# Score loops of two attention stages: value products issued two heads at a time in two column groups, with four probability buffers

**Profile.** The page is one execution under the profiler, slowest core; times in us unless marked ns, Lnnn a source line. Parts: engine busy times, 40 slices in busy tenths (PEclk is TensorE's granted clock), DMA queues, the critical chain, the costliest instruction groups (busy, mean ns, idle before and its releaser), DMA issues. The chain is left out here.

```text
span 3439.2 us, 36342 instructions
## 1 busy us (share of the span) xinstructions
PE 1824.9 (53%) x8937; PEld 1200.7 (35%) x8937; DVE 2088.5 (61%) x5729; ACT 822.9 (24%) x1954; POOL 603.8 (18%) x674
## 2 busy tenths in 40 slices
PE   4454995666337988322672223223222785198860
PEld 4432652443125654122441222122122432166650
DVE  6964663233785653413237999999998126455652
ACT  1123442323102323100431111111111441033320
POOL 0001221121331000145010000000000003761506
PEclk9996997877558999666886556665665887599985
DMA  5516433111007630324108000000000110254432
GB/s 199 191 63 114 101 75 111 39 41 46 30 17 122 131 79 21 107 59 82 38 21 295 24 0 0 0 0 0 0 0 0 37 54 25 64 154 124 134 97 58
DMA packets 287677, 236.89 MB, mean 69 GB/s; under 512 B 71483, under 2 KB 264152, under 8 KB 285198
## 3 DMA queue, kind: packets, MB, share of 16 engines
q1 hardware_dynamic: 234254, 184.06, 18.2%
q10 hardware_dynamic: 39424, 24.41, 3.6%
q0 software_dynamic: 13824, 26.43, 3.1%
HBM read 145.14 MB, written 83.23 MB: 66 GB/s over the span
## 5 line engine op out<-in xcount | busy, mean ns | idle before, releaser
L1048 PE MATMUL a_pO<-a_prob,a_vrow 96*32 96x192 f32 x1024 | 215.3, 334 | 3.7 <-ACT a_prob L1116 3.6
L1157 DVE TENSOR_REDUCE a_peak<-a_pS 96x2 f32<-96x384 f32 x256 | 131.1, 550 | 114.1 <-PE a_pS L1007 58.2
L2015 PE MATMUL f3b_up<-f_w_up,f3b_xt 128*128 x540 | 180.8, 417 | 35.4 <-DVE f3b_xt L2068 28.3
L1116 ACT ACTIVATE a_prob<-a_pT 96x384 f32<-96x384 f32 x256 | 122.3, 485 | 186.8 <-PE a_pT L1037 177.1
L3607 POOL TENSOR_TENSOR hT<-f_y,hT 128x128 f32 (+1 forms) x24 | 10.9, 454 | 817.0 <-ACT f_y L3732 817.0
L2074 DVE TENSOR_TENSOR f3b_hidden<-f3b_up,f3b_first 128x128 f32<-128x128 f32 x270 | 78.5, 291 | 121.8 <-ACT f3b_first L2053 116.5
L2053 ACT ACTIVATE f3b_first<-f3b_up 128x128 f32<-128x128 f32 x270 | 74.8, 277 | 300.0 <-PE f3b_up L2015 296.9
L3759 DVE MATCH_REPLACE8 f_sel_proc<-f_top,f_sel_proc 128x256 f32<-128x256 f32 x360 | 144.6, 409 | 0.0
L3752 DVE MAX8 f_top<-f_sel_proc 128x8 f32<-128x256 f32 x360 | 133.8, 414 | 0.0
L3628 PE MATMUL f_turn<-cst,f_sel_proc 128*128 128x128 f32 x48 | 13.4, 434 | 226.6 <-DVE f_sel_proc L3786 226.6
L3628 PE MATMUL f_turn<-cst,f_sel_in 128*128 128x128 f32 x96 | 23.6, 427 | 201.8 <-DVE f_sel_in L3771 201.8
(11 more groups left out here) (599 smaller groups left out, 5262.7 us busy)
## 6 DMA issues: line engine op xcount, KB each, us to landing
tok_xin<-in_x_dram SPq DMA_DIRECT2D x16, 2048.0 KB
f_xs<-zeros SPq DMA_DIRECT2D x43, 512.0 KB, 4.7
f3b_x<-f_xs SPq DMA_DIRECT2D x270, 64.0 KB
f_ys<-f3b_y SPq DMA_DIRECT2D x270, 64.0 KB
a_qA<-parts ACTq DMA_DIRECT2D x112, 96.0 KB, 3.2
a_kA<-parts ACTq DMA_DIRECT2D x112, 96.0 KB, 3.2
a_final<-scratch SPq DMA_DIRECT2D x80, 96.0 KB, 2.2
scratch<-a_o SPq DMA_DIRECT2D x128, 48.0 KB, 2.7
```

What stands on the lines that cost most here:

```text
L1048: last = pe.matmul(to, vrow[:, n % 2, half, h, :], prob[:, h % 2, half, :], start=(half == 0), stop=(half == 1))
L1116: act.activation(prob[:, h % 2, :, :], pT[:, h % 2, 0:2 * T].rearrange("p (a t) -> p a t", a=2), ACT.Exp, scale=scale).then_inc(exp_done, 1)
L1157: dve.tensor_reduce(peak[:, n % 2, :, h], pS[:, h % 2, 0:2 * T].rearrange("p (a t) -> p a t", a=2), AX, ALU.max).then_inc(max_done, 1)
L2015: pe.matmul(up[:, b % 2, 0:2 * F], xt[:, b % 2, :], w_up[:, :, :, :].rearrange("p e k f -> p (e k f)")[:, bass.ds(e * (2 * F), 2 * F)], st ...
```

**Old kernel.**

| | before |
|---|---|
| median of 3 runs | 3447.68 us (3441.12 to 3452.43) |
| profiled execution | 3440.99 us, span 3439.2 us |
| TensorE busy (matmul) | 1824.9 us, 53% |
| VectorE busy | 2088.5 us, 61% |
| ScalarE busy | 822.9 us, 24% |
| mean granted TensorE clock | 0.764 of full speed |

**Task.**

```python
# first attention stage
qkv = x @ W_qkv + b_qkv
q, k, v = jnp.split(qkv, 3, axis=-1)
qh = (q * scale).reshape(B * H, L, ch)
kh = (k * scale).reshape(B * H, L, ch)
vh = v.reshape(B * H, L, ch)
w = jnp.einsum('btc,bsc->bts', qh, kh)
w = jax.nn.softmax(w.astype(jnp.float32), axis=-1).astype(qh.dtype)
a = jnp.einsum('bts,bsc->btc', w, vh)

# second attention stage, after sorting by hash group
dots = jnp.einsum('bcie,bcje->bcij', bq, bk) * D ** (-0.5)
dots = jnp.where(self_mask, SELF_ATTN_VALUE, dots)
attn = jax.nn.softmax(dots, axis=-1)
bo = jnp.einsum('bcij,bcje->bcie', attn, bvv)
```

**Modification.**

`prob` has four buffers, one for each head modulo 4, in place of two. `mix` takes a pair of heads: it waits for both exponentials and issues, for each half of the 192 key positions, the even head's product and then the odd head's, so that the two column groups of `pO` alternate. The turned scores run a pair ahead: those of the first pair of the next element are issued ahead of the last `mix` of an element. The scores, the maxima and ScalarE's steps for the next element move to other places in the lists so as to fit.

```diff
@@ -731,6 +731,7 @@
     local = groups is None
     GROUP = 2
     A_RING = 4
+    PROBS = 4
     W = GROUP * T
     GROUPS = B // GROUP
     RING = 3
@@ -758,7 +759,7 @@
         peak = sb("peak", [HALF, 2, 2, HEADS])
         peak_parts, peak_rest = sb("peak_parts", [HALF, 2, 2, 3, HEADS], BF16), sb("peak_rest", [HALF, 2, HEADS])
         neg_parts = sb("neg_parts", [3 * HEADS, 2, T], BF16)
-        prob = sb("prob", [HALF, 2, 2, T])
+        prob = sb("prob", [HALF, PROBS, 2, T])
         o32 = [sb(f"o32_{u}", [2 * HD * SIDES] + ([HEADS, HALF] if local else [HEADS // SIDES, T])) for u in range(2)]
         final = sb("final", [P, 2, 3, T])
         pS, pT = ps("pS", [HALF, 2, 512]), ps("pT", [HALF, 2, 512])
@@ -1037,17 +1038,19 @@
                     last = pe.matmul(out, kt[u][:, h, HALF * half:HALF * half + HALF], moving, start=False, stop=True)
                 last.then_inc(shifted_ready, 1)
 
-            def mix(n, h):
-                if h == 0:
+            def mix(n, pair):
+
+                if pair == 0:
                     pe.wait_ge(v_copied, n + 1)
-                if h % 2 == 0:
-                    need(pe, o_copied, 4 * n + h // 2 + 1 - 2)
-                pe.wait_ge(exp_done, HEADS * n + h + 1)
-                to = pO[2 * HD * (h % 2):2 * HD * (h % 2) + 2 * HD, h // 2 % 2, 0:T]
+                need(pe, o_copied, 4 * n + pair + 1 - 2)
+                pe.wait_ge(exp_done, HEADS * n + 2 * pair + 2)
                 for half in range(2):
-                    last = pe.matmul(to, vrow[:, n % 2, half, h, :], prob[:, h % 2, half, :], start=(half == 0),
-                                     stop=(half == 1))
-                last.then_inc(weighted, 1)
+                    for h in (2 * pair, 2 * pair + 1):
+                        to = pO[2 * HD * (h % 2):2 * HD * (h % 2) + 2 * HD, pair % 2, 0:T]
+                        last = pe.matmul(to, vrow[:, n % 2, half, h, :], prob[:, h % PROBS, half, :], start=(half == 0),
+                                         stop=(half == 1), skip_group_check=True)
+                        if half == 1:
+                            last.then_inc(weighted, 1)
 
             def own_spread(n):
 
@@ -1061,26 +1064,34 @@
             if not local:
                 own_spread(0)
             values(0)
+            shifted(0, 0)
+            shifted(0, 1)
             for n in range(B):
                 more = n + 1 < B
-                shifted(n, 0)
-                for h in range(HEADS):
-                    if h + 1 < HEADS:
-                        shifted(n, h + 1)
-                    if more and h == 0:
+                after = n + 2 < B
+                for pair in range(HEADS // 2):
+                    if pair < 3:
+                        shifted(n, 2 * pair + 2)
+                        shifted(n, 2 * pair + 3)
+                    if more and pair == 0:
                         values(n + 1)
-                    first = 0 if n == 0 else 4
-                    if more and 2 * h + first < HEADS:
-                        scores(n + 1, first + 2 * h)
-                        scores(n + 1, first + 2 * h + 1)
-                    if more and 2 * h + first == HEADS:
+                    if more:
+                        first = range(4 * pair, 4 * pair + 4) if n == 0 else range(4, 7)
+                        for h in (first if pair == 0 or n == 0 and pair == 1 else ()):
+                            scores(n + 1, h)
+                    if after and pair >= 2:
+                        scores(n + 2, 2 * pair - 4)
+                        scores(n + 2, 2 * pair - 3)
+                    if more and pair == 3:
+                        if not local:
+                            own_spread(n + 1)
+                        shifted(n + 1, 0)
+                        shifted(n + 1, 1)
+                    mix(n, pair)
+                    if more and n > 0 and pair == 0:
+                        scores(n + 1, 7)
+                    if more and pair == 1:
                         maxima(n + 1)
-                    if more and h == 6 and not local:
-                        own_spread(n + 1)
-                    if n + 2 < B and h >= 6:
-                        scores(n + 2, 2 * h - 12)
-                        scores(n + 2, 2 * h - 11)
-                    mix(n, h)
 
         @block.scalar
         def _(act):
@@ -1112,8 +1123,8 @@
 
             def exps(n, h):
                 act.wait_ge(shifted_ready, HEADS * n + h + 1)
-                need(act, weighted, HEADS * n + h + 1 - 2)
-                act.activation(prob[:, h % 2, :, :], pT[:, h % 2, 0:2 * T].rearrange("p (a t) -> p a t", a=2), ACT.Exp,
+                need(act, weighted, HEADS * n + h + 1 - PROBS)
+                act.activation(prob[:, h % PROBS, :, :], pT[:, h % 2, 0:2 * T].rearrange("p (a t) -> p a t", a=2), ACT.Exp,
                                scale=scale).then_inc(exp_done, 1)
 
             load_a(act, 1, 0, 1, range(8))
@@ -1134,13 +1145,13 @@
                 more = n + 1 < B
                 for h in range(HEADS):
                     exps(n, h)
-                    if more and h == 1:
+                    if more and h == 3:
                         values(n + 1)
-                    if more and h == (4 if n == 0 else 2):
+                    if more and h == 5:
                         maxima(n + 1)
                     if n + 2 < B and h == 4 and local:
                         move(n + 2)
-                    if more and h == 6 and not local:
+                    if more and h == 7 and not local:
                         own_term(n + 1)
                     ahead = n // GROUP + 2
                     if ahead < GROUPS:
@@ -1225,20 +1236,24 @@
                 by_head(1)
             for n in range(B):
                 more = n + 1 < B
+                after = n + 2 < B
                 if more:
-                    for h in range(0 if n == 0 else 4, HEADS):
+                    for h in (range(4) if n == 0 else range(4, 7)):
                         maxima(n + 1, h)
                 out(n, 0)
-                if local and n + 2 < B:
+                if more:
+                    for h in (range(4, HEADS) if n == 0 else range(7, HEADS)):
+                        maxima(n + 1, h)
+                if local and after:
                     by_head(n + 2)
                 out(n, 1)
                 if n >= 2:
                     divide(n - 2)
-                out(n, 2)
-                if n + 2 < B:
-                    for h in range(4):
-                        maxima(n + 2, h)
-                out(n, 3)
+                for pair in range(2, HEADS // 2):
+                    if after:
+                        maxima(n + 2, 2 * pair - 4)
+                        maxima(n + 2, 2 * pair - 3)
+                    out(n, pair)
             divide(B - 2)
             divide(B - 1)
```

**Outcome.** Run time went up by 0.89%.

The changed kernel takes 3479.27 us (median of 4 runs, 3473.41 to 3481.39) against 3448.75 us before: a ratio of 1.0089, with a 95% interval of 1.0067 to 1.0110. It is slower, by about 30 us: clear of the noise, though under 1%.

A forecast was written before the change was run, and what follows sets the result against it. TensorE was taken to bound both score loops. With overlap, 90 us gained less about 25 us of new waits gave 65 us less, near 3385 us, with a range of 3335 to 3445.

The forecast's parts named there:

- TensorE bounded both loops before: Both score loops: TensorE busy 195.87 of 206 and 201.21 of 211 us, VectorE with 133.16 and 124.66 us of work.
- overlap was likelier than not: Value products in the two column groups: running at once was thought somewhat likelier than not, though no stretch showed it.
- five record slots in place of eight for a pair: Value products of two heads, if they overlap: 0.5 us saved per pair, 64 us over 128 pairs.
- half the changes between kinds of product: TensorE switching between turned-score and value products: two heads at a time save 0.20 us per pair, 26 us over 128 pairs.
- the new waits: Both loops: waits for exponentials, score buffers and the maxima's store, 0.5 to 1 us per element, 16 to 32 us in all.
- the pair's exponentials behind a ScalarE copy: First loop: the pair's product waits for the 1.46 us copy between exponentials 4 and 5; no separate size given.
- two score buffers: Three scores in a row meet only two buffers, adding waits; no separate size given.
- the store of the maxima: The maxima leave less time for their store, adding waits; no separate size given.
- the opposite case: Strongest way to slower: no overlap and waits of 1.5 us per element, 48 us against 26, about 3470 us; slower had chance 0.12.

**Why the prediction was wrong.**

**The main cause.** The change let GpSimd's two copies of each element (rows of the operands of the turned scores) run during VectorE's division of an earlier element's output by its sums, in the first score loop. The division's two operations on two SBUF operands went from 0.36 us each to about 1.07 and 1.50, the maxima behind them came late, TensorE waited 2.76 us in 12 of 16 elements, and the loop's mean granted clock fell from 0.99 to 0.78. This took more than the cheaper value products gave: the loop went from 205.0 to 229.1 us. With one wait added that holds the copies until the division is done, it took 177.6 us, and the kernel 0.9956 of the time before (0.9939 to 0.9974) in place of 1.0089 (1.0067 to 1.0110). In the second loop, whose work fell as much, waits for operand loads and the lower clock that came with them took all of the gain. The first value product of each loop also comes later, by 3.3 and 4.4 us: TensorE's list now has the turned scores of four heads and the scores of four ahead of it, where it had two and two.

**The account of the first loop.** Near the full clock TensorE's work fell from 195.7 us to 149.3 (the latter with the copies held, at a clock of 0.97), a saving of 46 us. The slower clock put 34 us back (183.7 against 149.3 us busy), and the idle time rose from 9 to 45 us, another 36. The difference is the 24 us by which the loop grew.

**Right: TensorE bounded both loops before, and overlap was likelier than not.** If the products of two heads overlapped, the prediction counted on five record slots in place of eight for a pair, and on half the changes between kinds of product, 90 us for both loops together. Measured, eight records take the time of four, 0.84 us, and TensorE's work near the full clock fell by 46 us in the first loop and 51 us in the second (209.1 to 157.9, the latter with the second loop's repeated loads left out), 98 us in all. The Trainium skill says that tiles of the array can work in parallel, and column groups are such tiles (TensorEngine Tiling (Array Packing), Key Properties: "Tiles operate independently"). This trace agrees, with eight records in 0.84 us. A little of the 98 us is work that moved ahead of the first value product, 12 and 15 records, and the share of the fewer changes was not measured by itself. The name of the change is misleading on one point: with all of the even head's products issued first a pair took 0.85 us, so the gain comes from putting two heads' products next to each other.

**Wrong: the new waits.** This is the step that failed. The prediction put them at 0.5 to 1 us per element, 16 to 32 us in all: for the pair's exponentials behind a ScalarE copy, for two score buffers, and for the store of the maxima. TensorE's idle time rose by 36 us in the first loop and 37 us in the second, 73 us or 2.3 us per element, and the lower clock cost 34 and about 14 us more (171.7 against 157.9 us busy in the second). The wait that it named for ScalarE's 1.46 us copy is small, 0.46 us at a time and 3.2 us in the first loop, and stands ahead of the turned scores. The wait for the two score buffers is larger: with the copies held, TensorE's waits for the maxima come to 17.9 us in the first loop. What the list left out were two others: VectorE's division held up by GpSimd's copies, and the second loop's operand loads. With the copies held and those loads not repeated, idle time in the two loops was 49 us against 18 before, 31 us more, at the top of what the prediction allowed for, and the kernel took 3386.7 us beside 3447.1 (one run each). The forecast set VectorE's busy time before, 133 us in the first loop, against TensorE's, with no thought for what would run beside its operations. The kernel before gave a warning: the division ended at 409.04 us, 0.6 us ahead of the first copy. The copies are released by the last turned score of an element, and that was moved forward by the change, while the division stayed behind the second copy-out.

**Wrong: nothing said that the clock hangs on the waits.** Of the 12 waits of 2.76 us, 8 had the granted clock at 1.2 GHz by their end or within 2 us behind it; with the copies held and waits of at most 0.9 us for the maxima, it stayed at 2.4 GHz from 333 us to the loop's end. In the first loop the clock and the waits cost about the same, 34 and 36 us.

**Missed: the second loop gained nothing.** Its work fell by 51 us, and it still took 218.1 us. TensorE waited for the operands of the scores, up to 6.4 us at a time: the change asks for the scores of the next element but one a pair earlier, and the last of their loads was issued 0 to 1.0 us before they were wanted and landed 5.4 to 6.7 us later. With the copies held and without the twelve repeated loads per element the loop took 179.1 us, against 216.0 with them. With six of the twelve, those of the scores, on another queue the waits moved to the turned scores, which then waited for the store of the maxima, and the loop stayed at 214.4 us. Why the loads take so long to land is open; an earlier issue of them was not tried.

**The time of the opposite case.** The prediction's strongest way to slower, 3470 us, was near the measured 3479, but by luck: it assumed that the products would not overlap, and they did.

**What to carry to other kernels.**

When TensorE's work is cut, look at what its semaphores release on the other engines: an operation that comes earlier can fall onto one it used to miss, and here a margin of 0.6 us decided 50 us of the loop. Price VectorE's operations on two SBUF operands together with what GpSimd does at that moment, and hold GpSimd's work by a semaphore where it has slack. Before counting a gain in a loop at 95% of one engine, check that the next limit, here the operand loads, lies below the new pace.

**What the runs showed of the hardware.**

A GpSimd copy held up VectorE's operations on two SBUF operands until it was over: in the element shown they ended 0.21 and 0.22 us after the copies, at 1.07 and 1.50 us in place of 0.36. A reciprocal with one operand, running into the same copy, kept 1.34 us, and maxima taken from PSUM kept 1.01 us for two beside a copy, in the kernel with the copies held until after the division. The Trainium skill states this as an exclusive lock on a shared port pair (SBUF — State Buffer, SBUF: two separate sides): of a GpSimd operation that reads SBUF and a "DVE op in a 2-port perf mode, or with two SBUF inputs", the one that starts first holds the pair until it ends. The trace agrees: 1.07 and 1.50 us beside the copies, 0.36 without them. One detail falls short of it: 0.21 us is less than the 0.36 us of the whole operation, so part of its time fell inside the copy.

I had not expected that the products of two heads, in two column groups, would overlap in either order: issued even, even, odd, odd they took 0.85 us for eight records, and alternating 0.84.
